# Mixture-of-experts loop: token rows gathered three experts ahead into four buffers

## The diff under test

`xg` gets four buffers (RING) and four semaphores. Table, tell and gather move from two to three experts ahead, and the making of `vals` and `pick` from three to four; these two and `ps_tab` keep the number of their buffers. In VectorE's round `tell` goes ahead of `low_part_x`. The prologue makes three experts' tables and gathers in place of two.

```diff
-        xg = sb("xg", [P, 2, HALVES, DIM])
+        xg = sb("xg", [P, RING, HALVES, DIM])
...
             def gather(i, q, ahead):
-                e, k = i * GROUP + q + ahead, (q + ahead) % 2
+                e, k = i * GROUP + q + ahead, (q + ahead) % RING
                 pool.wait_ge(s["rows_made"], e + 1)
-                need(pool, s["xt_full"], e * 2 - 2)
+                need(pool, s["xt_full"], (e - RING + 1) * 2)
...
-            fetch_vals(0, 1, 0)
-            gather(0, 0, 0)
-            fetch_vals(0, 2, 0)
-            gather(0, 1, 0)
+            for n in range(AHEAD):
+                fetch_vals(0, n + 1, 0)
+                gather(0, n, 0)
...
                         scatter(i, q, 2)
-                    if not ends(i, q, 2):
-                        gather(i, q, 2)
-                    if not ends(i, q, 3):
-                        fetch_vals(i, q, 3)
+                    if not ends(i, q, AHEAD):
+                        gather(i, q, AHEAD)
+                    if not ends(i, q, AHEAD + 1):
+                        fetch_vals(i, q, AHEAD + 1)
...
             def turn(i, q, ahead):
-                e, k = i * GROUP + q + ahead, (q + ahead) % 2
-                pe.wait_ge(s_gat[k], turns(2, i, q, ahead) * 32)
+                e, k = i * GROUP + q + ahead, (q + ahead) % RING
+                pe.wait_ge(s_gat[k], turns(RING, i, q, ahead) * 32)
...
                     gate_up(i, q)
-                    if not ends(i, q, 2):
-                        tabulate(i, q, 2)
+                    if not ends(i, q, AHEAD):
+                        tabulate(i, q, AHEAD)
...
+                    if not ends(i, q, AHEAD):
+                        tell(i, q, AHEAD)
                     if not ends(i, q, 1):
                         low_part_x(i, q, 1)
-                    if not ends(i, q, 2):
-                        tell(i, q, 2)
...
-                    if not ends(i, q, 3):
-                        make_pick(i, q, 3)
+                    if not ends(i, q, AHEAD + 1):
+                        make_pick(i, q, AHEAD + 1)
```

More of the change, by code:

```diff
@@ L1382, in phase_experts @@
         sb, banks, sem = scoped(nc, stack)
-        GROUP, RING = 8, 4
+        GROUP, RING, AHEAD = 8, 4, 3
         LOW_ON_POOL = ""
@@ L1404, in phase_experts @@
         s_raw = [sem(f"e_raw{j}") for j in range(RING)]
-        s_gat = [sem(f"e_gat{j}") for j in range(2)]
+        s_gat = [sem(f"e_gat{j}") for j in range(RING)]
         s = {n: sem("e_" + n) for n in """const pick_made second_made vals_made tab_full told rows_made xt_full xt_evac
@@ L1563, in down @@
                     mm.then_inc(s["y_full"], 1)
-            tabulate(0, 0, 0)
-            tabulate(0, 1, 0)
+            for n in range(AHEAD):
+                tabulate(0, n, 0)
             turn(0, 0, 0)
@@ L1670, in _ @@
             make_pick(0, 0, 0)
[L1671 to L1674, removed]
+            for n in range(AHEAD):
+                make_pick(0, n + 1, 0)
+                tell(0, n, 0)
             for w in "gu":
```

## The computation

```python
logits = x2 @ gate_w.T                                  # 2048 tokens, 64 experts
top_w, top_i = jax.lax.top_k(jax.nn.softmax(logits), 8)
pos = ...                                               # place of each token in its expert's list
xg = zeros(...).at[safe_loc].set(x2[tok])               # (64, 256, 512): tokens gathered by expert
h = silu(einsum('ecd,edf->ecf', xg, w_gate)) * einsum('ecd,edf->ecf', xg, w_up)
y = einsum('ecf,efd->ecd', h, w_down)
out = zeros(...).at[tok].add(y[loc] * weight[:, None])
x = x + tanh(g_ffn[1]) * out
```

## Where the time went without the edit

| | before |
|---|---|
| median of the executions | 3112.74 us |
| the profiled execution's own time | 3135.82 us |
| its span | 3134.1 us |
| TensorE matmul busy | 2642.8 us (84%) |
| VectorE busy | 2392.6 us (76%) |
| GpSimd busy | 1748.5 us (56%) |
| ScalarE busy | 1093.7 us (35%) |
| DMA, mean over the span | 84 GB/s |
| DMA, 2320 to 3100 us | 200 GB/s |
| mean granted TensorE clock | 0.9 of full speed |

### Its profile

The page is one execution under the profiler, slowest core; times in us unless marked ns, Lnnn a source line. Parts: engine busy times, 40 slices in busy tenths (PEclk is TensorE's granted clock), DMA queues, the critical chain, the costliest instruction groups (busy, mean ns, idle before and its releaser), DMA issues. The chain is left out here.

```text
span 3134.1 us, 39863 instructions
## 1 busy us (share of the span) xinstructions
PE 2642.8 (84%) x12312; PEld 1947.9 (62%) x12312; DVE 2392.6 (76%) x3613; ACT 1093.7 (35%) x1963; POOL 1748.5 (56%) x1049
## 2 busy tenths in 40 slices
PE   4888888888888888888888789999658899898997
PEld 2455555555555555555555478787558888888886
DVE  3499998999899999999999835666556666666664
ACT  2322232222222222222323233333134445454554
POOL 0267665756565666566556644344146666666665
PEclk8999998988898889888988989999778989899998
DMA  8310000000000110001000030110157777777785
GB/s 250 143 34 14 24 30 34 13 21 33 34 13 21 33 33 13 21 33 33 10 24 33 11 139 1 41 40 30 38 198 203 202 200 202 200 203 202 206 219 111
DMA packets 100835, 262.00 MB, mean 84 GB/s; under 512 B 11104, under 2 KB 19680, under 8 KB 100320
## 3 DMA queue, kind: packets, MB, share of 16 engines
q1 hardware_dynamic: 61024, 173.31, 15.8%
q0 software_dynamic: 28672, 67.13, 11.0%
q10 hardware_dynamic: 11008, 20.19, 1.9%
HBM read 193.21 MB, written 67.37 MB: 83 GB/s over the span
## 5 line engine op out<-in xcount | busy, mean ns | idle before, releaser
L478 POOL TENSOR_TENSOR wsum<-wsum,pick 128x1056 f32<-128x1056 f32 x240 | 638.2, 2659 | 70.5 <-DVE pick L808 53.6
L808 DVE TENSOR_SCALAR pick<-idx,g_lut 128x1056 f32<-128x1056 int32 x256 | 450.5, 1760 | 0.0
L536 ACT ACTIVATE attn<-ps_s,nmax 128x512 f32<-128x512 f32 x256 | 174.8, 685 | 741.4 <-DVE nmax L758 741.4
L462 POOL TENSOR_TENSOR qrot<-prod 128x512 f32<-128x512 f32 x128 | 162.4, 1291 | 354.9 <-DVE prod L742 354.9
L1467 POOL DMA_INDIRECT xg<-via_xn,rows x128 | 202.6, 1583 | 266.6 <-DVE rows L1652 238.5
L115 PE MATMUL ps_s<-kvT,qp 128*128 128x512 f32 x256 | 134.1, 524 | 248.8 <-ACT attn L536 208.1
L115 PEld LDWEIGHTS ps_s<-kvT,qp 128*128 128x128 f32 x256 | 56.6, 221 | 355.3 <-ACT attn L536 258.7
L1478 POOL DMA_INDIRECT out<-y_e,rows x128 | 219.5, 1715 | 52.5 <-issue 39.1
L1665 DVE TENSOR_TENSOR xgT<-ps_xg,xgT 128x512 fp32r<-128x512 f32 x128 | 84.9, 689 | 204.2 <-ACT xgT L1588 204.2
L612 PE MATMUL ps_q<-xT,wq 128*128 128x512 f32 x512 | 232.1, 596 | 8.7 <-DMA wq<-in_wq 8.7
L674 PE MATMUL ps_t<-attnT,kv 128*128 128x512 f32 x512 | 230.3, 592 | 0.8 <-ACT attnT L545 0.8
(11 more groups left out here) (224 smaller groups left out, 7591.4 us busy)
## 6 DMA issues: line engine op xcount, KB each, us to landing
raw_g<-in_w_gate SPq DMA_DIRECT2D x64, 512.0 KB, 5.1
raw_u<-in_w_up SPq DMA_DIRECT2D x64, 512.0 KB, 6.4
raw_d<-in_w_down SPq DMA_DIRECT2D x64, 512.0 KB, 3.6
idx<-in_idx SPq DMA_DIRECT2D x16, 528.0 KB, 3.6
via_lutw<-wsum ACTq DMA_DIRECT2D x16, 528.0 KB, 2.8
lw<-via_lutw SPq DMA_DIRECT2D x11, 768.0 KB, 11.9
fold<-in_woT ACTq DMA_DIRECT2D x4, 1024.0 KB, 21.3
x_sb<-in_x SPq DMA_DIRECT2D x4, 1024.0 KB, 18.3
```

The source lines that it names most:

```text
L478: pool.tensor_tensor(wsum[:, :], wsum[:, :], pick[:, k % PICKS, :], ALU.add)\
L536: act.activation(attn[:, b % 2, j, :], ps_s[j % 2][:, :], ACT.Exp, bias=nmax[:, b % 2, j:j + 1], accum_out=esum[:, b % 2, j:j + 1]).then_i ...
L808: dve.tensor_scalar(pick[:, k % PICKS, :], idx[:, :], float(k), g["lut"][:, k:k + 1], ALU.is_equal, ALU.mult).then_inc(s["picked"], 1)
```

## Timing with the edit

New time over old: 0.9563, so faster.

The kernel after takes 2988.68 us (median of four executions, 2946.83 to 2993.37), the kernel before beside it 3110.48 us (four, 3095.66 to 3125.87). The ratio is 0.9563, with a 95% interval of 0.945 to 0.9676: 3 to 5.5% faster. The time lies 7 us under the predicted 2996 us and inside the range of 2960 to 3050 us.

A forecast was written before the change was run, and what follows sets the result against it. The prediction took TensorE as busiest (90.5 us of 100), the expert loop being tied by a cycle through the gather. It summed 3112.7 - 85 - 35 + 3 to about 2996 us, range 2960 to 3050.

The forecast's parts named there:

- The waits go, 85 us: Expert loop: TensorE's waits for the gather in nearly every round, some 85 us over all rounds, should go.
- By the two more rounds that the gather gets: Expert loop: the gather gets two more rounds to land, so TensorE's waits for it, 85 us, should go.
- Half of the slow clock's 70 us comes back, 35 us: TensorE runs slow after each wait, about 1.1 us a round, some 70 us; fewer gaps return half, 35 us.
- The longer prologue takes back 3 us: Before the expert loop: the longer prologue costs about 3 us.
- DMA as the likeliest place of a new wait: Expert loop: DMA share goes from 0.77 to about 0.9, the likeliest place of a new wait.
- The way to slower, VectorE waiting for the table ahead of the low part of x: Late GpSimd values would delay each round's gate products; by 0.6 us a round, 3150 us; slower by over 0.5%: 0.03.
- The terms, -85 - 35 + 3: Whole kernel: 85 us of gather waits and 35 us of slow work saved, 3 us of prologue added; about 2996 us.

## Afterwards

### Why the prediction was right

**The main cause.** Before, every round of the expert loop closed a cycle: TensorE's transposes, ScalarE's evacuation, VectorE's low part of x, only then VectorE's reading of the table, GpSimd's issue of the gather, its landing, the next transposes. TensorE waited some 1.3 us a round for the gather and then worked for a while at a lower clock. The change cuts the cycle, and the round falls from 12.76 to 10.37 us, which is TensorE's own work at full clock. Between the first and the last transposes the loop fell by 150.1 us (803.7 to 653.6): TensorE's idle time from 82.25 to 1.76 us, 80.5 us of it, and its busy time for the same work from 721.45 to 651.84 us, 69.6 us of it, the clock going from 0.92 to 1.00. An estimate from the clock alone comes near this: 0.92 is the lower of the two levels (1.2 and 2.4 GHz) for 16% of 803.7 us, and half of that, 64 us, is lost.

**The waits go, 85 us: right.** 80.5 us less idle.

**By the two more rounds that the gather gets: this step was wrong in its reason.** The forecast said that the waits go because the gather has two more rounds to land. Three experts ahead give one more round than two, not two more, and that round wasn't needed. With nothing but VectorE's reading of the table moved ahead of the low part of x, at two buffers and two experts ahead, the kernel took 2947.8 us and 0.948 of the time before, with a round of 10.41 us and 0.4 us of waits for the gather: the gather then starts some 3 us earlier in the round and lands about 3 us before TensorE needs it. With four buffers and three experts ahead but the old order it took 2997.3 us and 0.964. Either cut breaks the cycle, so their gains don't add; the order's own share on top of the distance is about 0.17 us a round. Four buffers with neither the distance nor the order changed brought nothing (round 12.70 us, 3129.5 us).

**Half of the slow clock's 70 us comes back, 35 us: the mechanism was right, the size too small.** The forecast priced the work that TensorE does slowly behind its waits at 70 us, which was right (69.6 us), but all of it came back. The forecast kept half for gaps that would remain, and none did: TensorE is busy 100.00 of 100 us in the middle of the loop. That the slow work follows the waits was shown by putting waits back into the changed kernel. A wait of 0.7 us in each round left the clock at 1.00 (2320 to 2930 us) and made the round 0.84 us longer; one of 1.8 us brought the clock to 0.86 and made the round 3.51 us longer, about double itself. The Trainium skill, page "TensorE: Matmul & The Clock Gate", section "HAM oscillation — how this bites in real kernels", describes a kernel whose TensorE falls to the lower clock at each wait for a DMA and runs the next piece of work slowly; the traces here agree for the longer waits, with down products of 0.63 us behind a wait and 0.39 us later in the same round. The waits in that kernel are about 3 to 5 us long; here 1.6 to 2.0 us were enough in every one of the 60 rounds.

**The longer prologue takes back 3 us: right as far as can be told.** The first transposes start at 2302.7 us in place of 2300.3. With the longer prologue and the old order they start at 2302.4 us, and in the two other kernels with the short prologue, order alone and four buffers alone, at 2295.3 and 2297.0, so the start alone moves by some us between executions.

**DMA as the likeliest place of a new wait: it didn't come.** The DMA share went from 0.77 to 0.92 and the rate from 201 to 250 GB/s, near the forecast of 0.9; GpSimd's scatter issues grew from 1726 to 2114 ns while its gather issues fell from 1596 to 1102 ns, and weights and gathers still came in time, as TensorE has no wait left from 2320 to 2950 us. VectorE rose to 81 and GpSimd to 77 busy of 100.

**The way to slower, VectorE waiting for the table ahead of the low part of x: it cost nothing.** VectorE does wait for the table now, 0.4 us a round (23.5 us in 60), but the low part of x behind it still waits for ScalarE (36.5 us in 61), so it isn't later. The delay feared behind it, values late from GpSimd, didn't appear: TensorE's weight load waited 4.8 us for them before and not at all after. It was 10.1 us with four buffers and three experts ahead in the old order.

**The sum.** The terms, -85 - 35 + 3, gave 117 us less. The medians fell by 122 us and the two profiled spans by 147 us; the ratio's interval, 0.945 to 0.9676 of 3110 us, covers 101 to 171 us less. That the median sits so near the forecast is partly luck: the loop itself gave 30 us more than was put down (150 for 120), the slow work 35 us more and the waits 4.5 us less, while the profiled execution of the kernel before happened to lie 25 us above its median.

### What to carry to other kernels

When a wait for a transfer returns in every round, follow the cycle back to what lets the transfer be issued, and look for an instruction that stands in line behind work it doesn't need: moving it may do as much as more buffers and more distance. More buffers alone bring nothing when the issue waits for its addresses. Price a returning wait of TensorE with the slow work behind it, read from the duration of the same product early and late in the round, and where the new schedule leaves no waits, count all of that back; short waits may carry little or no such surcharge.

### What was not expected of the hardware

- A short wait and a long one don't cost in proportion: 0.7 us a round cost 0.84 us, 1.8 us cost 3.51 us. In the kernel before none of the 22 rounds with a wait of up to 0.88 us had slow down products, and 32 of the 40 with longer waits had. There is no sharp border in these figures: with four buffers alone a round with a wait of 0.89 us was slow, with the short gap put back none of up to 0.91 us was, and rounds of the kernel before with 1.1 to 2.2 us went both ways. What decides between them wasn't tried.
- The DMA engines carried 250 GB/s at a share of 0.92 without a wait of TensorE for it. From 2320 to 2950 us, 62.9 of the 156.4 MB went through GpSimd's queue, which carries its indirect DMAs.
- How long a gather's issue and landing take depends on its place in the round. The landing took 4.1 us (median) after the change and 4.2 us with the order alone, but 7.1 us with the old order at three experts ahead and 6.3 us with four buffers alone. Its issue on GpSimd moved with it: on average 1.10 and 1.09 us in the first two, 1.83 and 1.60 us in the others. In the traces of all seven kernels, the 164 gathers of the loop that GpSimd issued while VectorE ran no instruction with all its inputs in SBUF took 0.96 to 1.01 us each; beside such an instruction they took 0.96 to 2.08 us. So VectorE's work beside the issue may be what lengthens it; no run isolated this.
